# One turn of TensorE in an attention loop: the products of two key tiles stand together, or on both sides of the experts

**Trace summary.** One profiled execution on the slowest core, in us unless ns is written; L12 is line 12 of the kernel. 1 busy time (PEld: TensorE's weight loads), 2 busy tenths in 40 slices (PEclk: granted clock), 3 DMA queues, 4 the chain that ended last, 5 costly groups with the idle time before them and its releaser, 6 DMA issues. The chain is left out here.

```text
span 3123.3 us, 50148 instructions
## 1 busy us (share of the span) xinstructions
PE 2823.6 (90%) x17704; PEld 1308.1 (42%) x17704; DVE 1170.7 (37%) x2385; ACT 2344.3 (75%) x3071; POOL 347.8 (11%) x597
## 2 busy tenths in 40 slices
PE   5888877589999997799999977999999779999999
PEld 3677766243333333433333334333333253333333
DVE  7777777532232224222222233222222252222222
ACT  2577762348999985399998952999999628999998
POOL 0477744110000000100000001000000010000000
PEclk9999998689999998799999987999999889999999
DMA  3000005470312004803030027230300164213000
GB/s 112 4 0 0 0 32 190 156 98 1 52 19 34 1 15 147 118 3 52 1 52 1 14 89 148 31 52 1 52 1 15 49 158 62 31 22 52 1 8 21
DMA packets 69642, 148.10 MB, mean 47 GB/s; under 512 B 7744, under 2 KB 35008, under 8 KB 63168
## 3 DMA queue, kind: packets, MB, share of 16 engines
q1 hardware_dynamic: 69440, 145.38, 22.7%
HBM read 93.90 MB, written 51.45 MB: 47 GB/s over the span
## 5 line engine op out<-in xcount | busy, mean ns | idle before, releaser
L1151 ACT ACTIVATE att_probs<-att_s_ps 128x1024 f32<-128x1024 f32 x2048 | 1931.7, 1030 | 300.2 <-PE att_s_ps L1091 300.2
L1102 PE MATMUL att_pv_ps<-att_probs,values 128*17 128x512 f32 x8192 | 982.7, 597 | 0.0
L1091 PE MATMUL att_s_ps<-qst,kst 50*128 50x512 f32 x4096 | 756.3, 446 | 1.1 <-ACT att_probs L1151 1.1
L1186 DVE TENSOR_TENSOR att_biased<-att_x_ps,att_bpair 128x512 f32<-128x512 f32 x256 | 177.1, 692 | 1511.0 <-PE att_x_ps L1126 1511.0
L1091 PEld LDWEIGHTS att_s_ps<-qst,kst 50*128 50x128 f32 x4096 | 308.5, 186 | 620.6 <-ACT att_probs L1151 452.1
L1126 PE MATMUL att_x_ps<-att_wp,xt 128*128 128x512 f32 x1536 | 493.6, 429 | 13.0 <-DVE att_wp L1162 13.0
L1102 PEld LDWEIGHTS att_pv_ps<-att_probs,values 128*17 128x17 f32 x8192 | 187.8, 97 | 498.8 <-issue 335.5
L1126 PEld LDWEIGHTS att_x_ps<-att_wp,xt 128*128 128x128 f32 x1536 | 249.8, 189 | 223.4 <-issue 185.3
L325 PE MATMUL sweep_pred<-state,wr 128*128 128x128 f32 x2048 | 271.0, 287 | 49.9 <-DVE state L310 31.2
L325 PEld LDWEIGHTS sweep_pred<-state,wr 128*128 128x128 f32 x2048 | 247.2, 197 | 74.4 <-DVE state L310 54.0
L357 POOL TENSOR_TENSOR sweep_free<-sweep_kept,drive 128x128 f32<-128x128 f32 x512 | 249.1, 513 | 179.9 <-ACT sweep_kept L333 178.7
(11 more groups left out here) (142 smaller groups left out, 1342.0 us busy)
## 6 DMA issues: line engine op xcount, KB each, us to landing
pieces<-qk_piece SPq DMA_DIRECT2D x64, 512.0 KB, 2.8
qst<-pieces SPq DMA_DIRECT2D x96, 256.0 KB
kst<-pieces SPq DMA_DIRECT2D x96, 256.0 KB
xy<-in_x SPq DMA_DIRECT2D x16, 512.0 KB, 7.8
proj_x<-in_x SPq DMA_DIRECT2D x16, 512.0 KB, 4.4
x<-proj_x SPq DMA_DIRECT2D x16, 512.0 KB, 2.9
att_wpair<-in_wexp SPq DMA_DIRECT2D x16, 512.0 KB, 26.1
out<-acc SPq DMA_DIRECT2D x16, 512.0 KB, 2.8
```

The source lines that it names most:

```text
L1091: ins = nc.tensor.matmul(s_ps[:, u % BANKS, h, :], kst[rows, g % 2, pair, kt * P:(kt + 1) * P], qst[rows, g % 2, pair, it * SPAN:(it + 1) ...
L1102: ins = nc.tensor.matmul(pv_ps[32 * h:32 * h + VC, :], values[:, kt, g * GH + h, :], probs[:, (2 * key + h // 2) % SLOTS_OF_PROBS, h % 2, ...
L1151: nc.scalar.activation(probs[:, u % SLOTS_OF_PROBS, :, :], s_ps[:, u % BANKS, :, :], ACT.Exp, scale=HD ** -0.5).then_inc(exp_done, 1)
L1186: nc.vector.tensor_tensor(biased[:], x_ps[:], bpair[:, g % 2, :], ALU.add).then_inc(x_taken, 1)
```

**Old kernel.**

| what | value |
|---|---|
| time, median of 3 runs | 3121.81 us (3118.0 to 3124.29) |
| the profiled execution, its own time | 3124.95 us |
| its span | 3123.3 us |
| granted TensorE clock, mean | 0.951 |
| TensorE matmuls (PE), busy | 2823.6 us, 90% |
| ScalarE (ACT), busy | 2344.3 us, 75% |
| VectorE (DVE), busy | 1170.7 us, 37% |
| L1151 ACT exponentials x2048 | 1931.7 us busy, 300.2 us idle before them, all released by PE L1091 |
| L1091 PE scores x4096 | 756.3 us busy, 1.1 us idle before them |
| L1102 PE products x8192 | 982.7 us busy, 0.0 us idle before them |
| L1126 PE experts x1536 | 493.6 us busy, 13.0 us idle before them |
| 1692 to 1724 us, inside attention | PE busy 31.79 of 32.00 us, ACT 28.89, DVE 7.62, granted clock 1.00 |

**Task.**

```python
attn = jnp.einsum('bqhd,bkhd->bhqk', q, k) / jnp.sqrt(jnp.asarray(hd, x.dtype))
attn = jax.nn.softmax(attn, axis=-1)
attn_out = jnp.einsum('bhqk,bkhd->bqhd', attn, v).reshape(B, S, D)
...
expert_out = jnp.einsum('bsd,edf->bsef', x, W_experts) + b_experts
moe_out = jnp.einsum('bsef,bse->bsf', expert_out, combine)
return attn_out + moe_out
```

**Change tried.** In each turn the products of the second of two key tiles move from the place right behind those of the first to the end of the turn, behind the second scores and the experts. The two calls behind the loop stay.

```diff
                     if key:
                         products(key - 2)
-                        products(key - 1)
                     scores(key + 1)
                     experts(key // 2)
+                    if key:
+                        products(key - 1)
                 products(KEYS - 2)
                 products(KEYS - 1)
                 turn_back(SPANS_OF_BATCH - 1)
```

**Estimate beforehand.** TensorE was taken to bound attention. The terms summed as 3122 + 61 + 20 - 13 = 3190 us; 3188 us was predicted, 8 times in 10 between 3150 and 3205.

**After the run.** Run time went up by 2.5%.

The changed kernel takes 3199.76 us, the median of 4 runs (3196.52 to 3202.94), against 3122.73 us before (3118.0 to 3124.29): a ratio of 1.0248, with a 95% interval of 1.0234 to 1.0263. It is slower by 77 us.

The account below looks back on a forecast made before the run.

Parts of the forecast that it names:

- TensorE bounds attention and ScalarE does not: In attention, TensorE's scores and products idle about a microsecond in all; ScalarE idles 300.2 us, always until scores arrive.
- The edge of a block of products costs 0.12 us, read as the block's 1.84 us less four steps of 0.43, and is paid twice: 61 us.: In each turn, cutting the products' block in two pays its 0.12 us edge twice: 61 us over 512 turns.
- The scores and the experts keep their edges, whatever follows.: In each turn, the edges of the scores' and experts' blocks stay as before, whichever block comes next.
- The copy of a span's sums now stands too close to the products that wait for it: 0.33 us, 60 times, 20 us.: At a span's end, products wait 0.33 us for the copy, 60 times: 20 us added.
- The turning back no longer waits for VectorE: 13 us gained.: At a span's end, the turning back's 0.21 us idle for VectorE goes, 60 times: minus 13 us.
- The exponentials are over and the slots of probabilities are free in time.: Exponentials needed by the late products end long before, and probability slots are freed before ScalarE wants them; no term added.

**Why the prediction was right.**

The cause of the outcome is that each block of products costs TensorE a fixed 0.12 to 0.13 us beside its matmuls, and the new order has two such blocks to a turn where the old one had one. In the traces a turn's products took 1.84 us from start to start, and take 0.98 + 0.99 us. With the products cut in another way, the experts back at the end of the turn, the kernel still took 3184.7 us against 3125.3, with 4.185 us to a turn instead of 4.057: 0.128 us in each of the 508 turns that have products. With one of the experts' three matmuls of a turn put between the products, before the second scores, these again took two blocks of 0.98 us, though their place was the early one. Of the 77 us some 65 are this, some 5 a slightly longer block of experts, and the rest is a wait of 18 us for a copy against 13 us that another wait no longer costs.

- *TensorE bounds attention and ScalarE does not.* It held. With half of each exponential but the first six of a batch left out the old order took 3117.2 us and the new one 3201.2: the distance between the orders stays, 84 us in one run each against 77, though ScalarE's exponentials in the new order fell from 1944 to 1122 us.
- *The edge of a block of products costs 0.12 us, read as the block's 1.84 us less four steps of 0.43, and is paid twice: 61 us.* It held: the second block costs 0.13 us, 65 us over 508 turns (it was reckoned over 512). Not in the forecast were the experts, which took 0.90 us before products and 0.89 before scores. With them the turn grew by 0.138 us, 70 us in all. The two digits of the rows leave an uncertainty of 0.01 us in such a difference, which is 5 us over the kernel.
- *The scores and the experts keep their edges, whatever follows.* It held to 0.01 us, the experts' above. For the products it doesn't matter either what follows: they took 0.99 us before scores and, with the experts last in the turn, 0.98 before experts.
- *The copy of a span's sums now stands too close to the products that wait for it: 0.33 us, 60 times, 20 us.* Measured: 18.1 us in 60 waits. With the last products of each span alone put back in front of the second scores the wait went and the kernel took 3173.4 us, 26 us less than with the change; 8 of these come from the 60 blocks that were whole again.
- *The turning back no longer waits for VectorE: 13 us gained.* Measured: 12.8 us before in 60 waits, none after.
- *The exponentials are over and the slots of probabilities are free in time.* It held: in the new order no matmul of the products is listed as waiting for an exponential; 35.2 us of their weight loads' idle time are put down to exponentials, in 97 gaps of 0.36 us, as long as the gaps in which nothing is waited for. Of the 363.0 us that ScalarE idles before its exponentials 358.3 are for scores.

The sum of the forecast was 3190 us and the likeliest time 3188; 3199.8 was measured. The miss of 10 to 12 us is nearly all in the turn: 70 us where 61 were reckoned. Half of that is an edge of 0.13 us read as 0.12, and half the experts' 0.01 us, both at the limit of what two digits show.

On what the edge is made of: the Trainium skill, on the page "TensorEngine Tiling (Array Packing)", section "Key Properties", says that changing the tiling mode drains TensorE, and that tiles of one mode can load and multiply side by side. The rows agree with both as far as they go. The scores (50 rows by 128 columns), the products (128 by 17) and the experts (128 by 128) have three shapes; at each change from one to another the next weight load starts only about where the last matmul is drawn to end (behind the last products' loads 0.85 us pass without one, behind those of the scores and the experts 0.36), while inside a block of products loads go on every 0.43 us beside the matmuls and cost nothing to be seen. That the mode makes the edge, and not the size of the weights to be loaded, no run here shows: each cut that was tried changed both. One hint points to the loads: the edge is 0.12 to 0.13 us for the products, whose loads take 97 ns on average, and 0.20 for the experts, whose loads take 189 ns, as if the first load of each block lay bare. That is argued from two sizes and not shown.

**What to carry to other kernels.**

Where TensorE is the bound and its matmuls come in several shapes, count the changes of shape in a turn of the loop: the same matmuls in more blocks cost more, here 0.13 us for an added block of products and 0.20 for an added block of experts (with one of their three matmuls set apart they took 0.43 and 0.66 us instead of 0.89). The price can be read before the change, as the distance from a block's start to the next block's less its steps. An order that only feeds the other engines more evenly gains nothing while TensorE is full, and it can move a matmul right behind the copy that it waits for, here 18 us.

**What the runs showed of the hardware that was not expected.**

- The releaser that the profile names for idle weight loads can be the wrong one by far. The scores' loads sat idle 620.6 us before, 452.1 of it "for the exponentials", and 870.9 us after, 857.8 of it for them. With exponentials of 600 ns instead of 1028 on average in the new order it was still 871.4 us, 800.0 of it "for the exponentials". What grew is the number of scores that follow products: their loads come 0.85 us after the last load, and 0.36 us where they follow the experts.
- The busy time of a group of matmuls overstates what more blocks cost. That of the products grew by 97.2 us, as the last matmul of each block is drawn over the start of the next block, and the turns grew by 70 us in all. The distance between starts tells the price.
